# A four-layer graph network on one core: stages reordered, rows loaded further ahead, the check of the adjacency entries moved to stages two and three

**Profile.** The page is one execution under the profiler, slowest core; times in us unless marked ns, Lnnn a source line. Parts: engine busy times, 40 slices in busy tenths (PEclk is TensorE's granted clock), DMA queues, the critical chain, the costliest instruction groups (busy, mean ns, idle before and its releaser), DMA issues. The chain is left out here.

```text
span 1613.4 us, 27792 instructions
## 1 busy us (share of the span) xinstructions
PE 1267.9 (79%) x8498; PEld 893.1 (55%) x8498; DVE 1252.6 (78%) x2435; ACT 609.7 (38%) x965; POOL 409.1 (25%) x202
## 2 busy tenths in 40 slices
PE   6289998898888898878887986738887876987554
PEld 4278787787777777767675665513243333333122
DVE  3888878876778888857665455669989989998995
ACT  3744444443111111112221354426724753662332
POOL 0000000000000000010000000067856775785782
PEclk8699999999899999989998999879999998999898
DMA  5379888885676676556656465477867875786792
GB/s 201 110 278 334 302 301 315 313 316 206 238 258 247 245 259 247 213 180 213 212 198 202 141 205 163 157 240 256 285 216 245 274 270 197 258 274 224 259 296 72
DMA packets 97370, 379.94 MB, mean 235 GB/s; under 512 B 12186, under 2 KB 21154, under 8 KB 89122
## 3 DMA queue, kind: packets, MB, share of 16 engines
q1 hardware_dynamic: 93156, 377.24, 67.5%
q10 hardware_dynamic: 4160, 2.10, 0.4%
HBM read 343.09 MB, written 36.21 MB: 235 GB/s over the span
## 5 line engine op out<-in xcount | busy, mean ns | idle before, releaser
L526 POOL TENSOR_TENSOR s2T<-feat,adjt 128x1024 f32<-128x1024 f32 x128 | 381.3, 2980 | 156.5 <-DVE state L559 117.2
L399 PE MATMUL PS<-mT,idf 128*128 128x512 f32 x512 | 254.2, 630 | 125.9 <-DVE mT L562 125.9
L568 DVE TENSOR_TENSOR_SCAN y<-PS,state,s2T 128x1024 f32<-128x1024 f32 x128 | 299.2, 2340 | 28.0 <-POOL s2T L526 15.4
L1103 PE MATMUL PS<-y,mT 128*128 128x256 f16 x2048 | 247.4, 282 | 46.2 <-DMA mT<-scratch_mT 44.1
L1103 PEld LDWEIGHTS PS<-y,mT 128*128 128x128 fp8e4 x2048 | 204.2, 101 | 84.7 <-issue 54.8
L399 PEld LDWEIGHTS PS<-mT,idf 128*128 128x128 f32 x512 | 93.8, 196 | 281.7 <-DVE mT L562 196.3
L476 ACT ACTIVATE PS<-y2b,Aneg 128x1024 f32 (+1 forms) x128 | 141.7, 1115 | 185.9 <-DVE y L568 180.8
L562 DVE TENSOR_TENSOR mT<-y,adjt 128x1024 f32<-128x1024 f32 x128 | 174.2, 1362 | 17.0 <-PE PS L399 17.0
L1040 PE MATMUL PS<-y,s1T 128*128 128x262 f16 x1024 | 135.4, 280 | 52.3 <-DVEq L1393 25.6
L1127 POOL TENSOR_TENSOR xs<-xn,b1row 128x128 f32 (+1 forms) x32 | 14.5, 453 | 632.7 <-issue 389.5
L1457 DVE SCALAR_TENSOR_TENSOR adjt<-adjt 128x1024 f32<-128x1024 f32 (+1 forms) x96 | 151.4, 1577 | 11.4 <-DVE xn L1466 6.3
(11 more groups left out here) (207 smaller groups left out, 1462.0 us busy)
## 6 DMA issues: line engine op xcount, KB each, us to landing
adjt<-scratch_bc SPq DMA_DIRECT2D x256, 512.0 KB, 4.6
adjt<-in_adj_dram SPq DMA_DIRECT2D x32, 2048.0 KB, 8.5
mT<-scratch_mT SPq DMA_DIRECT2D x96, 512.0 KB, 5.0
adjt<-in_adj_dram SPq DMA_DIRECT2D x32, 1024.0 KB, 5.2
adjt<-in_adj_dram SPq DMA_DIRECT2D x64, 512.0 KB, 4.2
scratch_mT<-mT SPq DMA_DIRECT2D x32, 512.0 KB, 7.8
scratch_s1T<-s1T SPq DMA_DIRECT2D x32, 512.0 KB, 6.7
s1T<-scratch_s1T SPq DMA_DIRECT2D x32, 512.0 KB, 6.0
```

The source lines that it names most:

```text
L399: ins = p.matmul(PS[:, sums_at(h) + b, :], idf[:], hC[i % NHC][:, b * BANK:(b + 1) * BANK], start=False, stop=(n == DS - 1))
L526: g.tensor_tensor(dBu[:, i % 2, :], half(dtu4, a, h), BC[:, i % NB, 0, :], ALU.mult).then_inc(S["m_dBu"], 1)
L568: v.tensor_tensor_scan(hh[:, i % 4, :], decay(i), dBu[:, i % 2, :], state[:, i:i + 1], ALU.mult, ALU.add).then_inc(S["m_h"], 1)
L1103: ins = p.matmul(PS[:, par, 0:2 * D], mT[:, par, j * P:(j + 1) * P], y[:, j, 0:2 * D], start=(j == 0), stop=(j == NT - 1))
```

**Starting point.**

| | us |
|---|---|
| three runs | 1608.73, 1616.5, 1619.6 |
| median | 1616.5 |
| the profiled execution | 1615.28 |
| its span, first to last instruction | 1613.4 |
| TensorE busy | 1267.9 (79%) |
| VectorE busy | 1252.6 (78%) |
| ScalarE busy | 609.7 (38%) |
| GpSimd busy | 409.1 (25%) |
| mean granted TensorE clock | 0.940 of full speed |
| DMA, mean over the span | 235 GB/s |

**Computes.**

```python
# layer 0: attention over neighbours, propagated twice
U = softmax(where(adj > 0, leaky_relu(x @ a[:F] + (x @ a[F:]).T, 0.2), -9e15), axis=1)
rowsum = sum(U * 0.5 * U, axis=1); coe = sigmoid(temp)
prop = U @ x; xi = x * rowsum[:, None]
feat = soft_threshold(coe[2] * (prop - xi) + (1 - coe[2]) * (x + prop - xi), 1e-6)
pu = U @ feat
odd = feat - coe[3] * pu
even = pu + odd * rowsum[:, None]
odd = coe[0] * odd + (1 - coe[0]) * h0
out = coe[1] * even + (1 - coe[1]) * odd
# layer 1: graph convolution, a = adj + I, d = rsqrt(a.sum(1))
out = (d[:, None] * a * d[None, :]) @ (x @ weight) + bias
# layer 2: graph convolution, layernorm, then a state-space block (256 inner channels, 16 states)
h = layernorm(relu(adj @ x @ gcn_w + gcn_b)) * ln_g + ln_b
xc, z = split(h @ w_in); u = silu(causal_conv4(xc) + conv_b); dbc = u @ w_xp
dt = softplus(dbc[:, :8] @ w_dt + b_dt); B, C = dbc[:, 8:24], dbc[:, 24:]
# for each row t: hst = exp(dt * A) * hst + dt * B * u; y[t] = hst @ C[t]
out = ((y + u * D_skip) * silu(z)) @ w_out
# layer 3: weights of the entries as distances; w(r) = exp(-2 (1/r - 1)^2) if r < 1, else 0
out = w(adj) @ (x @ W + B)
```

**Modification.**

- The check takes three quarters of the columns in stage two (1536 KB a tile, so 2.69 MB of loads), a quarter in stage three and none in four. `cnt` has two parts.
- In stages three and four the masks go round in four buffers (two of mT, two of s1T); the adjacency columns of stage three come after the mask two tiles on. A product waits for `c_tail` or `d_tail`, which VectorE raises after its first operation on the sums, in place of the end of the norm.
- `opening` runs 28 of the 32 products of the next stage's first two tiles before the last lagging steps of stages two and three.
- In stage two the projection stands between the two products, a tile later; waits at the start are split by tile. GpSimd multiplies feat by k2 and adds it to xs in four pieces (`own`), scales each h0 tile and adds it to xs; VectorE's tail then has one operation with xs where it had four. The low part adds the scaled product to xs instead of keeping it in feat, so stage three has one operation less.
- In the scan stage the row loads of B and C are issued by a loop whose index is four steps ahead, the first eight in stage four. The sums of dt come in four pieces, the output projection in two, and norms, roots and gate stand at other steps.

```diff
-        CHECK = {"b": (0, N // 2), "c": (N // 2, 3 * N // 4), "d": (3 * N // 4, N)}
+        CHECK = {"b": (0, 3 * N // 4), "c": (3 * N // 4, N)}
...
+        masks4 = [m[:, k, :] for m in (mT, s1T) for k in range(2)]
+        NM = len(masks4)
+        HEAD = NT - 4
...
-        PE_AHEAD = {8: range(8), 10: range(8, 16), 12: range(16, 18), 14: range(18, 20), 16: range(20, 22), 18: [22], 20: [23], 26: [24], 28: [25]}
...
+        PE_AHEAD = {8: range(8), 10: range(8, 16), 12: range(16, 18), 14: range(18, 20), 16: range(20, 22), 18: [22], 20: [23], 26: [24], 27: [25], 29: [26], 30: [27]}
...
         SYNC_AHEAD = 23
...
-        SYNC_D = {18: [0]}
+        SYNC_D = {18: [0], 26: [1]}
...
+            def row(k, i, c, a):
+                done = ("m_dBu", "m_hC")[k]
+                q.wait_ge(S[done], c * PER + (CR[done] + i + 1 - NB))
+                passed(q)
+                n = DS * k + i % DS
+                q.dma_start(BC[:, i % NB, k, :], bcd[n:n + 1, bass.ds(a * T, T)].rearrange("o t -> (o t)").partition_broadcast(P)).then_inc(S[f"m_{'BC'[k]}{i % NB}"], 16)
...
+                q.wait_ge(S["m_bcS"], CR["m_bcS"] + 16)
+                q.wait_ge(S["c_chk"], NT)
+                for i in range(NB):
+                    row(0, i, 0, 0)
+                    row(1, i, 0, 0)
+                return
...
                 for i in range(PER):
-                    if i + 1 < PER:
-                        row(0, i + 1)
-                    row(1, i)
+                    for k, j in ((0, i + NB + 1), (1, i + NB)):
+                        if j < PER:
+                            row(k, j, c, a)
+                        elif more:
+                            if (k, j) == (0, PER):
+                                q.wait_ge(S["m_bcS"], c * 16 + (CR["m_bcS"] + 32))
+                            row(k, j - PER, c + 1, a + 1)
                     if more and i == SYNC_AHEAD:
                         ahead(0, c + 1, a + 1)
...
+                    for n, term in enumerate(terms):
+                        ins = p.matmul(PS[:, FRONT + b, :], idf[:], term[:, b * BANK:(b + 1) * BANK], start=(n == 0), stop=(n == 3))
+                    if b == TB - 1:
+                        ins.then_inc(S["m_dts"], 1)
...
+                        ins.then_inc(S["m_yo"], 1)
+                if more:
+                    early({0: lambda: project(0, TPC // 2), 1: lambda: project(TPC // 2, TPC)})
+                else:
+                    project(0, TPC)
...
                 if more:
-                    early({0: lambda: ahead(1, c + 1, a + 1), 1: lambda: gated(c, a, NH - 1), 4: norms, 6: roots})
+                    early({1: lambda: (gated(c, a, NH - 1), ahead(1, c + 1, a + 1)), 5: norms, 6: roots})
...
-                    q.wait_ge(S["b_x1"], it - 1)
+                    q.wait_ge(S["b_q"], it - 1)
...
-                tiles(q, step, at=between(SYNC_D, lambda k: mamba_sync(q, 0, k)) if st == "d" else {})
+                    if static is None or static < NT:
+                        if static is None or static >= NM:
+                            q.wait_ge(S[st + "_prod"], it - (NM - 1))
+                        elif st == "d":
+                            q.wait_ge(S["c_prod"], NT - (NM - 1) + static)
+                        elif static < 2:
+                            q.wait_ge(S["b_s2"], NT - 1 + static)
+                        else:
+                            q.wait_ge(S["b_prod"], NT - 3 + static)
+                        passed(q)
+                        q.dma_start(masks4[par].bitcast(U8), stM[bass.ds(it, 1)].rearrange("o p n -> (o p) n")).then_inc(S[f"{st}_ldM{par}"], 16)
+                    if st == "c" and (static is None or static >= 2):
+                        entries(st, it - 2, par % 2, None if static is None else static - 2)
+                tiles(q, step, lag=2, per=NM, at=between(SYNC_D, lambda k: mamba_sync(q, 0, k)) if st == "d" else {})
...
                     for j in range(NT):
+                        if static in (0, 1) and j == 0:
+                            p.wait_ge(S["a_tail"], NT - 1 + static)
+                        if static == 0 and j in (0, HEAD):
+                            p.wait_ge(S["a_low"], NT if j else HEAD)
                         p.matmul(PS[:, 2 * par, 0:2 * D], s1T[:, par, j * P:(j + 1) * P], y1b[:, j, :], start=(j == 0), stop=(j == NT - 1))
+                if static is None or static >= 3:
+                    project("b", W1, it - 3, 1 - par)
+                if static is None or static < NT:
                     p.wait_ge(S["b_s2"], it + 1)
                     passed(p)
                     for j in range(NT):
                         ins = p.matmul(PS[:, 2 * par + 1, 0:2 * D], s2T[:, par, j * P:(j + 1) * P], y2b[:, j, :], start=(j == 0), stop=(j == NT - 1))
                     ins.then_inc(S["b_prod"], 1)
-                if static is None or static >= 2:
-                    project("b", W1, it - 2, par)
+            def opening(st, prev, y):
+                def products():
+                    p.wait_ge(S[prev + "_low"], HEAD)
+                    for it in range(2):
+                        p.wait_ge(S[f"{st}_ldM{it}"], 16)
+                        p.wait_ge(S[prev + "_tail"], NT - 1 if prev == "b" else NT - 1 + it)
+                        for j in range(HEAD):
+                            p.matmul(PS[:, it, 0:2 * D], masks4[it][:, j * P:(j + 1) * P], y[:, j, 0:2 * D], start=(j == 0), stop=False)
+                return products
...
+            tiles(p, step, lag=3, ended=opening("c", "b", y1))
...
                         if static is None or static >= 2:
-                            p.wait_ge(S[st + "_x"], it - 1)
+                            p.wait_ge(S[st + "_tail"], it - 1)
                         passed(p)
-                        for j in range(NT):
-                            ins = p.matmul(PS[:, par, 0:2 * D], mT[:, par, j * P:(j + 1) * P], y[:, j, 0:2 * D], start=(j == 0), stop=(j == NT - 1))
+                        for j in range(HEAD if static in (0, 1) else 0, NT):
+                            ins = p.matmul(PS[:, par % 2, 0:2 * D], masks4[par][:, j * P:(j + 1) * P], y[:, j, 0:2 * D], start=(j == 0), stop=(j == NT - 1))
...
+            def own(k):
+                r = slice(k * NT // 4, (k + 1) * NT // 4)
+                g.tensor_tensor(feat[:, r, :], feat[:, r, :], k2[:, r].unsqueeze(2).broadcast_to([P, NT // 4, D]), ALU.mult).then_inc(S["b_own"], 1)
+                g.wait_ge(S["b_own"], 2 * k + 1)
+                g.tensor_tensor(xs[:, r, :], xs[:, r, :], feat[:, r, :], ALU.add).then_inc(S["b_own"], 1)
+            g.wait_ge(S["s_ex"], 3)
+            g.wait_ge(S["a_feat"], NT)
+            own(0)
             def step(it, par, static):
+                tile = lambda ap, t: ap[:, bass.ds(t, 1), :].rearrange("p o d -> p (o d)")
+                if static is None or static < NT:
+                    g.wait_ge(S[f"b_h{par}"], (it - par) * 8 + 16)
+                    passed(g)
+                    g.tensor_scalar(h0t[:, par, :], h0t[:, par, :], sc[:, 26:27], None, ALU.mult).then_inc(S["b_hs"], 1)
+                    g.wait_ge(S["b_own"], 2 if static is not None and static < 4 else 8)
+                    g.wait_ge(S["b_hs"], it + 1)
+                    passed(g)
+                    g.tensor_tensor(tile(xs, it), tile(xs, it), h0t[:, par, :], ALU.add).then_inc(S["b_q"], 1)
+                if static in (1, 2, 3):
+                    own(static)
                 if static is None or static >= 2:
                     g.wait_ge(S["b_x1"], it - 1)
                     passed(g)
-                    g.tensor_tensor(xs[:, bass.ds(it - 2, 1), :].rearrange("p o d -> p (o d)"), xn[:, par, :], b1row[:], ALU.add).then_inc(S["b_cp"], 1)
+                    g.tensor_tensor(tile(xs, it - 2), xn[:, par, :], b1row[:], ALU.add).then_inc(S["b_cp"], 1)
...
+                if static is None or static >= 3:
+                    t = it - 3
+                    s.wait_ge(S["b_y"], t + 1)
+                    s.activation(y1[:, bass.ds(t, 1), 0:D].rearrange("p o d -> p (o d)"), PS[:, 5, 0:D], ACT.Copy, scale=dsc[:, bass.ds(t, 1)]).then_inc(S["b_hi"], 1)
...
                     s.wait_ge(S["c_prod"], it + 1)
                     if static is None or static >= 2:
-                        s.wait_ge(S["c_x"], it - 1)
-                    s.activation(ta[:, par, 0:D], PS[:, par, D:2 * D], ACT.Copy).then_inc(S["c_ta"], 1)
+                        s.wait_ge(S["c_tail"], it - 1)
+                    s.activation(ta[:, par, 0:D], PS[:, par, D:2 * D], ACT.Copy, scale=deg[:, bass.ds(it, 1)]).then_inc(S["c_ta"], 1)
...
             ct(v.tensor_scalar(deg[:], dinv[:], sc[:, 8:9], None, ALU.mult))
+            ct(v.tensor_tensor(dinv[:], deg[:], dsc[:], ALU.mult))
+            ct(v.tensor_scalar(rsum[:], k2[:], sc[:, 27:28], coe[:, 1:2], ALU.mult, ALU.add))
...
                 v.sem_inc(S["b_tail"], 1)
                 ct(v.tensor_tensor(tb[:, 0:D], tb[:, 0:D], tb[:, D:2 * D], ALU.add))
```

(25 more changed lines are left out.)

159 lines of the change are left out of this document (72 added, 87 removed).

**Estimate beforehand.** VectorE was taken to set stage two, mask loads stage three, mask loads and ScalarE waits stage four, VectorE the scan. Terms -5.4 + 4.5 - 3 - 2 - 14.5 - 18 - 5 - 4 = -47.4 took 1616.5 to 1569 us, range 1540 to 1600.

**Outcome.**

| | before | changed |
|---|---|---|
| median, us | 1613.5 (4 runs) | 1566.5 (4 runs, 1565.9 to 1569.1) |
| the profiled execution, us | 1615.28 | 1566.52 |
| its span, us | 1613.4 | 1564.7 |

The account below looks back on a forecast made before the run.

Parts of the forecast that it names:

- Stage two, each tile: Stage two: fewer VectorE tail operations against a wider check, net -0.20 us a tile, -5.4 us in all.
- Its start: Start of stage two: VectorE stands 4.6 us for GpSimd's late first operations, costing +4.5 us (0 to +10).
- rival (d): Stage two: GpSimd and VectorE exclude each other, so added GpSimd work is taken from VectorE, 1622 us; chance 0.04.
- From stage to stage: Stage changes: products moved ahead into the gap save 3 us at the first change and 2 at the second.
- Stage three: Stage three: four mask buffers remove the load wait; VectorE's chain is next, 4.40 us a tile, -14.5 us.
- rival (b): Stages three and four follow VectorE and ScalarE chains more, gaining only 7 and 9 us: 1586 us; chance 0.22.
- Stage four: Stage four: the mask buffers remove 18.2 us of load waits, the removed check is not on the path; -18 us.
- Into the scan: Before the first scan: rows loaded in stage four leave an idle queue, GpSimd's lag 7.9 us for 13.34; -5 us.
- Inside the scan: Scan's chunk changes: split projection and dt sums gain, a later store costs 4.6 to 6.2 us each; -4 us in all.
- rival (a): Scan: the late store is hidden because ScalarE or TensorE is late there anyway, 1550 us; chance 0.15.
- Rival (c): Stage two: DMA becomes the bound, 11.0 us a tile at 244 GB/s, 1648 us; chance 0.04.

Follow-up runs that it names:

- own_vector: Changed kernel with stage two's feat, xs and h0 terms back on VectorE as four operations, GpSimd keeping only the bias: 1606.4 us.
- check_three: Changed kernel with the check as before, half in stage two, a quarter each in three and four, first scan rows loaded after the last check: 1551.2 us.
- no_opening: Changed kernel without the 28 products of the next stage's first two tiles run ahead of the lagging steps: 1571.4 us.
- ring2_loads: Changed kernel with two mask buffers instead of four, stage three's adjacency columns asked for ahead of the tile's own mask: 1607.8 us.
- check_rows: check_three with stage four's quarter in the last part of each buffer, so six of the first eight scan rows load in stage four: 1545.5 us.
- late_tail: Changed kernel with products and ScalarE's evacuations in stages three and four waiting for the norm's end, as before: 1568.7 us.
- store_early: Changed kernel with the store of the next chunk's dbc issued after step 19 instead of 23: 1552.7 us.
- own_tile: Changed kernel with GpSimd's product of feat and k2 and its sum made tile by tile (128x128) instead of in four 128x1024 pieces: 1565.3 us.
- best: Changed kernel with store_early, check_rows, late_flag and own_tile joined, plus one small GpSimd operation after its first reduction: 1526.6 us.
- late_flag: Changed kernel with GpSimd's reduction of the check's count, and the flag made of it, put behind the scan stage: 1568.2 us.
- best_held: best with one added wait, so GpSimd's scan products begin behind stage four's last norm: 1520.8 us.
- ring2: Changed kernel with two mask buffers instead of four in stages three and four, the order of loads kept: 1708.5 us.

**Why the prediction came out.**

The total was under 3 us off, with steps that missed on both sides, so that it came so close is luck.

- **Stage two, each tile: the mechanism right, the size half.** I gave -0.20 us. Of 8.66 us 8.56 are left, -0.09. The check's 1.06 and the operations' -1.3 came as worked out; the waits and gaps between VectorE's operations, put at 0.05, took some 0.15. TensorE's wait on L1512 is gone, but not the wait for VectorE: it stands at the norm now, 30.2 us where 32.4 were to go. That VectorE sets the stage is shown by own_vector and check_three.
- **Its start: the step failed, and its price was too low.** I gave +4.5 us for a stand of VectorE on GpSimd's own(0), by the 7.9 us of the earlier trace rows. There was neither lag nor stand. What came in their place is that GpSimd's large operations stretched VectorE's first mask and check by 3.7 us and the later pieces the tiles behind them: the first five tiles took 47.0 us where before they took 38.8. This is the mechanism of rival (d), at one place; over the whole stage that rival falls, since without GpSimd's part the kernel is 40 us slower (own_vector). Stage two came out at +5.9 where I had -0.9.
- **From stage to stage: the size near, the cause in part another.** I gave -3 and -2 to the products that run ahead; the first four tiles gave -5.1 and -2.3. The moved products are worth 2.0 and 0.9 by the traces (no_opening). The four buffers give the first change 3.7: with two of them and the opening kept it took 35.3 us, against 31.6 (ring2_loads). The two overlap, since their sum is more than the 5.1.
- **Stage three: right.** The ring took the loads out (ring2_loads), 28 tiles gave 16.9 where I had 14.5 for 29, so rival (b) falls here. I expected VectorE's chain at 4.40 us a tile to be next; TensorE is, at 4.24.
- **Stage four: the size right, the reason half wrong.** I gave all 18 us to the ring and nothing to the check, "which is not on the path". That step failed: check_three and check_rows show that leaving the check out of this stage is worth 10 us. With the check kept there (check_rows) the stage takes 184.7 us where before it took 195.7, so the other changes give 11.0; by no_opening and late_tail the opening is 0.9 of that and the earlier release nothing, which leaves some 10 to the ring, by subtraction. Once the check is gone the ring, apart from the place of the row loads, is worth under 3 (ring2_loads): by that the mask loads were late mainly beside the check's. That ScalarE's waits stay (16.0 against 12.3) and that some on VectorE come out (5.2) was right.
- **Into the scan: right**, -6.1 for -5, and GpSimd's lag 7.42 for 7.9. But the 7.9 was taken for an idle queue, and the loads ran at 249 GB/s beside it (before, 422 to 430 us), so it was a lucky choice of row; the mechanism itself is shown by check_rows.
- **Inside the scan: the mechanism right, two sizes off.** The store stood in the way with 4.09 to 4.2 us a change where I had 4.6 to 6.2, and store_early, which takes that away, gives 14.2 us of the scan back: rival (a) falls. Without the late store the scan is 17 us shorter than before (14.2 + 2.8), where I had 23. Both together left -2.8 for -4.

Rival (c) falls: stage two moves 309 GB/s, above the 269 at which it would have told against the change, and waits for no load behind its start.

So errors hid each other: stage two came out 6.8 us worse than forecast; the changes of stage, stages three and four and the scan's start took 49 us off where I had 42.5, so 6.7 better. The stretch ahead of stage two, 2.6 shorter by no forecast, outweighs the 1.2 missing in the scan. What I did not see is the change's largest cost: a quarter of the check, moved to the stage that VectorE sets, lost 32 us there and won 16 elsewhere.

**What to carry to other kernels.**

Work for an engine that is spare on average belongs in the stage where that engine is spare, even if a stage that is free of it runs faster: price both stages by the link that closes last in each. When a loop is moved ahead in a queue, look at everything that is placed by the loop's index: it moves with it. A removed lag is only a gain if what starts earlier does not fall on another engine's chain; hold it back by a wait if it does.

**What the runs showed of the hardware.**

GpSimd's first operation after a reduction across partitions comes late: by 7.42 us in the changed kernel's scan, 6.80 in check_rows, 8.3 in own_tile. In best, a small operation right behind the first reduction, whose wait had long been over, takes that lag in stage one:

```profile
48.41 0.18 POOL L1187 TENSOR_TENSOR warm<-warm 128x1 f32<-128x1 f32 x1 [7.80 <-issue]
```

Stage two's first operation then starts 0.3 us after its wait is over (411.42 us), and in late_flag, with no reduction ahead of it, the scan's first product shows no lag either. So the lag is paid once, by whatever comes first. The changed kernel's stage two shows none without such an operation. There the first operation holds its wait itself, where in own_tile an instruction of its own stands between; as the operations differ in kind and size too, no run shows that this is the reason.

The lag was 13.39 us in check_three and 13.34 in the earlier trace rows, with eight row loads under way; with six of the eight there before (check_rows) it was 6.80. It is not any load that does it: the lags of 8.3 in own_tile and 7.9 in the earlier trace rows ran beside 232 and 249 GB/s, the two long ones beside 264 and 240. What about the row loads does it stays open. The Trainium skill (GPSIMD Engine Reference, 2.1 Instruction dispatch) puts the first call to freshly loaded code at about 6 us more, with no visible instruction, and says that new code can be loaded by DMA. The lags here are longer, and the trace shows no transfer during the changed kernel's 7.42 us (0 GB/s from 1003 to 1017), so that they are this load is not shown.

A VectorE operation of 0.23 or 0.29 us took 2.25 and 2.28 beside a GpSimd product of 2.3 us, to that product's end. At the start of the changed kernel's stage two the first check began at 411.26; GpSimd's second operation ended at 413.53, and 3.35 us from there give 416.88, where the check ended at 416.75. The Trainium skill (SBUF — State Buffer, "SBUF: two separate sides") calls the ports that the two share an exclusive lock, held for a whole instruction by whichever starts first, for GpSimd's operations and for those of VectorE that read two inputs from SBUF or run in a two-port mode; late_flag and these rows agree. What it costs here: best_held, which starts the products after the last norm, is 5.8 us faster than best.

The 17th tile of stage four takes 7.38 us in most of these kernels, 9.05 in check_three and ring2_loads, 10.67 in ring2 and 10.69 in own_tile, with the same work on a TensorE that is busy throughout; the granted clock of the stretch is 1.00, 0.81, 0.68 and 0.68. In own_tile TensorE had been at work without a pause since 898.1 us, last on products of dt whose operands have 8 rows, and the granted clock was 0.50 to 0.52 (1.2 GHz is 0.50) from 918 to 922 us; the changed kernel, after the same instructions, kept 1.00 (2.4 GHz).
